# Top-k of a mixture-of-experts layer: one index search for three rounds of maxima

## The chip, the cores and the metric

The kernel runs on one core of a Trainium2 chip, in one launch. The metric is the device time of that launch in microseconds (us). The kernel before took 237.17, 237.39 and 248.97 us in three runs, with a median of 237.39 us. Lower is better.

Engine names: PE is the matmul engine (PEld its weight loads), DVE the vector engine, ACT the scalar engine, POOL the general-purpose engine; SP only issues DMAs here. Each engine runs its own instruction list in order and waits on semaphores.

## The reference, cut to what matters

16 images of 49 patches give 784 tokens of 192 values. A token embedding, a linear-attention layer and a layer norm make `h`; then comes a mixture of 16 experts in which each expert picks its own tokens, plus a shared expert, and a second layer norm:

```
scores = jax.nn.sigmoid(x @ gate_weight.T)               # 784 x 16
capacity = math.ceil(n / E * TOP_K)                       # 98
topk_score, topk_ids = jax.lax.top_k(scores.T, capacity)  # each expert: its 98 best tokens
xg = x[topk_ids]
gate = silu(einsum('ecd,efd->ecf', xg, Wg)); up = einsum('ecd,efd->ecf', xg, Wu)
out = einsum('ecf,edf->ecd', gate * up, Wd) * topk_score[..., None]
y = zeros((n, d)).at[topk_ids.reshape(-1)].add(out.reshape(-1, d))
y = y + silu(x @ Ws_g.T) * (x @ Ws_u.T) @ Ws_d.T          # shared expert
h = layernorm(h + y)
```

All of it is float32. For each expert the kernel needs the 98 largest logits and their token numbers; their order within the 98 does not matter.

## The kernel before, in words

The program has one instruction list per engine, written out by hand in the blocks `block.sync`, `block.tensor`, `block.scalar`, `block.gpsimd` and `block.vector`. The written order and the semaphores are the only schedule.

**Stages.** Embedding and attention run over eight tiles of 98 tokens. The last of them leaves the gate logits (`logits`, L494), which ACT copies into `rank_in` (`copy_logits`, L780): rows 0 to 31 hold the first 392 tokens, rows 32 to 63 the second 392. The gate weights are repeated, so rows 16 to 31 and 48 to 63 repeat rows 0 to 15 and 32 to 47. Then two things run side by side.

- DVE ranks. Thirteen rounds (`ROUNDS`) each take the eight largest of every row (`dve.max`, MAX8, L1245), find their column numbers (`find`, `dve.max_index`, L1240: a MATCH_VALUE_LOAD and a FIND_INDEX8), and write a copy of the row without them (`dve.match_replace`, L1250). The search of round n-1 stands between the MAX8 and the MATCH_REPLACE8 of round n. The row copies rotate through three buffers, `left(n)`. After the last round two instructions turn indices into token numbers (L1254, L1255) and raise `top_ready`.
- PE computes the shared expert (`shared`, L502, and `shared_down`, L522, for the first four tiles). ACT applies the activation (`silu_shared`, L786 and L787, six times), POOL multiplies gate and up (L997); DVE does the last of these products itself (L1259), after the ranking.

**Joining.** When PE is through with its part it runs seven filler matmuls, `keep_busy(7)` (L313), and waits for `top_ready`. It turns values and token numbers into columns (two transposes, L623 and L624), ACT copies them to `top_T` (L854), and a matmul with the reversing matrix `rev` (L627) puts the second half's list upside down. DVE compares the two lists place by place, keeps the larger (`pick`, L1265 to L1269) and writes the row numbers `row_i` (L1270). From these POOL gathers the tokens of the first experts (`gather`, L1005). Meanwhile PE does the other four `shared_down` tiles and one more filler.

**Experts.** For each of the 16 experts PE turns the gathered rows (L637), runs gate and up (`gate_up_low` L649, `gate_up` L657) and `down` (L670); DVE and ACT split the operands of `down` into two parts; POOL adds each result to `y_rows` in memory by row number (L1021). Five experts' weights fit into `w_sb`; the loads of the others wait for `down_done`. The end is a sum over seven banks and the second layer norm.

**Queues.** SP's list: input loads, the rows of `h` as they are made (L285, L286), `token_sb` (L288), then a wait for `base_added` (L290) and the store of the base of `y` (L291), then the later experts' weights (L295), the load of `y` (L298) and the output (L302).

Of the kernel before, what the change touches and what calls it, by code (L numbers as in the profile page):

```python
# [63 lines left out]
C_RTB = C_EPS + 1  # L64
C_N = C_RTB + NH * H

# [5 lines left out]
def build(nc, x, w_patch, w_proj, w_o, params, mu, consts, token_no, w_gate, w_exp, ws_gu, ws_d, out):  # L72
# [3 lines left out]
    with ExitStack() as ctx:  # L76
        def sb(name, shape, dt=F32):
            return ctx.enter_context(nc.sbuf_tensor(name, shape, dt))

        def sem(name):  # L80
            return ctx.enter_context(nc.semaphore(name))
# [11 lines left out]
        wsd_sb = sb("wsd_sb", [128, FSK, D])  # L93
        rank_in = sb("rank_in", [64, 3, HALF])

# [36 lines left out]
        def sproj(name, shape, dt=F32):  # L132
# [26 lines left out]
        up_s = sb("up_s", [128, SBUFS, HALF])  # L159
        top_val = sb("top_val", [48, 8 * ROUNDS])  # L160
        top_idx = sb("top_idx", [48, 8 * ROUNDS], U32)
        top_row = sb("top_row", [48, CAP])
        top_T = sb("top_T", [CAP, 2, 48])
        pick = sb("pick", [CAP, 5, E])
# [44 lines left out]
        r1_var, r1_std, r1_ready, h1_ready, h1T_psum, h1T_ready = (sem(n) for n in (  # L209
            "r1_var", "r1_std", "r1_ready", "h1_ready", "h1T_psum", "h1T_ready"))  # L210
        top_max, top_left, up_s_ready = sem("top_max"), sem("top_left"), sem("up_s_ready")
        w_in = [sem(f"w_in{n}") for n in range(WRING)]
# [40 lines left out]
        def of_tile(j):  # L253
            return slice(j * TT, (j + 1) * TT)

        def r_bank(j):
            return bank[6 + j % 2]
# [7 lines left out]
        def _(sp):  # L265
# [21 lines left out]

            sp.dma_start(token_sb[:, :], token_no).then_inc(tokens_in, 16)  # L288

            sp.wait_ge(base_added, 1)  # L290
# [15 lines left out]
        def _(pe):  # L306
# [4 lines left out]
            def keep_busy(n, b=2):  # L311
                for _ in range(n):
                    pe.matmul(bank[b][0:TT, 0:HALF], cst[:, 0:TT], cst[:, 0:HALF], start=True, stop=True)  # L313
# [306 lines left out]

            keep_busy(7)
            pe.wait_ge(top_ready, 1)
            pe.transpose(bank[3][0:CAP, 0:48], top_val[:, 0:CAP], ident[0:48, 0:48])  # L623
            pe.transpose(bank[3][0:CAP, 48:96], top_row[:, :], ident[0:48, 0:48]).then_inc(top_psum, 1)  # L624

            pe.wait_ge(topT_ready, 1)
            pe.matmul(bank[2][0:CAP, 0:2 * E], rev, top_T[:, :, 32:48], start=True, stop=True).then_inc(rev_psum, 1)  # L627
            for j in range(NT // 2, NT):
# [76 lines left out]
        def _(act):  # L705
# [71 lines left out]
            def copy_logits(j):  # L777
                act.wait_ge(logit_psum, j + 1)
                rows = slice(j // NH * 32, j // NH * 32 + 32)
                act.copy(rank_in[rows, 0, of_tile(j % NH)], r_bank(j + 1)[rows, D:D + TT]).then_inc(logit_ready, 1)  # L780

# [62 lines left out]
            def copy_base(j):  # L844
                act.wait_ge(shared_y, j + 1)
                act.copy(y_base[:, 0, j, :], bank[6 + j % 2][0:TT, 0:D]).then_inc(base_ready, 1)

            for m in range(2 * FSK):
                silu_shared(m)
                if FSK <= m < 2 * FSK - 1:  # L850
                    copy_base(2 * (m - FSK))
                    copy_base(2 * (m - FSK) + 1)
            act.wait_ge(top_psum, 1)
            act.copy(top_T[:, :, :].rearrange("p a b -> p (a b)"), bank[3][0:CAP, 0:96]).then_inc(topT_ready, 1)  # L854
            act.wait_ge(pick_ready, 1)
# [169 lines left out]
        def _(dve):  # L1025
            order = [0]

            def link(ins):

                order[0] += 1  # L1030
                ins.then_inc(v_order, 1)
                dve.wait_ge(v_order, order[0])
# [201 lines left out]

            def left(n):
                return rank_in[0:48, n % 3, :]

            def find(n):
                eight = slice(8 * n, 8 * n + 8)
                return dve.max_index(top_idx[:, eight], top_val[:, eight], left(n))  # L1240

            for n in range(ROUNDS):
                eight = slice(8 * n, 8 * n + 8)

                dve.max(top_val[:, eight], left(n)).then_inc(top_max, 1)  # L1245
                if n >= 1:
                    find(n - 1)
                if n < ROUNDS - 1:
                    dve.wait_ge(top_max, n + 1)
                    dve.match_replace(left(n + 1), top_val[:, eight], left(n), -3e38).then_inc(top_left, 1)  # L1250
                    dve.wait_ge(top_left, n + 1)
            dve.wait_ge(top_max, ROUNDS)
            link(find(ROUNDS - 1))
            link(dve.tensor_copy(top_row[:, :], top_idx[:, 0:CAP]))  # L1254
            dve.tensor_scalar(top_row[32:48, :], top_row[32:48, :], float(HALF), None, ALU.add).then_inc(top_ready, 1)  # L1255

# [5 lines left out]
            dve.wait_ge(rev_psum, 1)  # L1262
            va, ia = top_T[:, 0, 0:E], top_T[:, 1, 0:E]
            vb, ib = bank[2][0:CAP, 0:E], bank[2][0:CAP, E:2 * E]
# [72 lines left out]
def constants():  # L1337
# [5 lines left out]
    c[TT, C_TRI:C_TRI + TT] = 1.0  # L1343
    c[:CAP, C_REV:C_REV + CAP] = np.eye(CAP)[::-1]
    c[0:KB, C_SLO + KB:C_SLO + 128] = np.eye(KB)
# [67 lines left out]
```

## Time and profile before

| | |
|---|---|
| runs, us | 237.17, 237.39, 248.97 (median 237.39) |
| the profiled execution, us | 237.56 |
| its span, first to last instruction, us | 235.7 |
| mean granted TensorE clock | 0.991 |
| PE busy, share of the span | 92% |
| DVE, ACT, POOL busy | 63%, 42%, 37% |
| chain that ended last, by engine | PE 68%, DVE 21%, ACT 4%, DMA 3% |
| chain, lines of the ranking | L1245 3%, L1240 3%, L1250 3% |
| FIND_INDEX8 | 13, 0.552 us each |

The span is that of one profiled execution; what lies around it (237.56 less 235.7) is launch and end. A busy share is an average over the whole span, so the stages have to be read one by one. The chain of waits is followed back from the last instruction: at each step to what released it, or to the instruction before it on the same engine.

### The profile page before, as it was taken

How to read it: one execution, taken by the hardware profiler on the slowest of the kernel's cores; microseconds unless marked ns; L12 is line 12 of the kernel's file. 1: busy time of each engine (PE TensorE's matmuls, PEld its weight loads, DVE VectorE, ACT ScalarE, POOL GpSimd, SP SyncE). 2: the span in 40 equal slices, each digit the busy share in tenths (PEclk: the TensorE clock that was granted, in tenths of full speed). 3: DMA queues.
4: the chain of work that ended last, by engine and by line, in shares of the span. 5: the costliest groups of instructions: out<-in, count | busy, mean ns of one | idle time of the engine just before them, and what ended most of it. 6: DMA issues, size and time to landing. Idle time of an engine off the chain costs nothing.

```text
span 235.7 us, 5029 instructions
## 1 busy us (share of the span) xinstructions
PE 216.8 (92%) x1960; PEld 179.0 (76%) x1960; DVE 148.1 (63%) x351; ACT 100.1 (42%) x221; POOL 87.8 (37%) x110
## 2 busy tenths in 40 slices
PE   7999999888989999999986999999999999999950
PEld 3545555787878876576576999999999999999950
DVE  5353669989766651999829655555555555555472
ACT  2031573254444354633245554444445554445502
POOL 9020435786744210331066244342435434342000
PEclk9999999999999999999999999999999999999996
DMA  6999995000000011100012289999999999511403
GB/s 204 389 302 417 420 432 231 3 3 0 23 17 20 17 34 34 56 0 0 0 46 76 72 290 329 310 300 321 298 331 305 328 309 311 218 16 14 118 0 102
DMA packets 10343, 39.46 MB, mean 167 GB/s; under 512 B 2489, under 2 KB 6014, under 8 KB 8272
## 3 DMA queue, kind: packets, MB, share of 16 engines
q1 hardware_dynamic: 7614, 36.47, 42.7%
q0 software_dynamic: 2560, 2.66, 6.0%
q8 instruction: 16, 0.26, 0.5%
q14 instruction: 7, 0.06, 0.1%
q10 hardware_dynamic: 146, 0.01, 0.0%
HBM read 36.07 MB, written 3.06 MB: 166 GB/s over the span
## 4 chain that ended last, share of the span: by engine, by line
PE 68%; DVE 21%; ACT 4%; DMA 3%; issue 2%; ACTq 0%; SPq 0%; DVEq 0%; POOLq 0%
PE banks L657 18%; PE banks L670 11%; PE banks L649 10%; PE banks L365 5%; PE banks L322 4%; DVE top_val L1245 3%; DVE pT L1132 3%; DVE top_idx L1240 3%; PE banks L445 3%; DVE rank_in L1250 3%; PE banks L353 3%; PE banks L474 2%; DVE wd_lo L1286 2%; PE banks L333 2%; PE banks L494 2%
## 5 line engine op out<-in xcount | busy, mean ns | idle before, releaser
L657 PE MATMUL banks<-xT,w_sb 128*128 128x98 f32 x384 | 46.7, 278 | 0.0
L657 PEld LDWEIGHTS banks<-xT,w_sb 128*128 128x128 f32 x384 | 44.1, 192 | 1.5
L1021 POOL DMA_INDIRECT y_rows<-o_exp,row_i x14 | 22.3, 1596 | 47.8 <-DMA y_rows<-o_exp,row_i 37.7
L1286 DVE TENSOR_TENSOR wd_lo<-w_sb,wd_hi 128x1152 fp32r<-128x1152 f32 x16 | 25.0, 1565 | 16.9 <-ACT wd_hi L876 16.9
L870 ACT ACTIVATE silu_g<-banks 128x294 f32<-128x294 f32 x32 | 13.3, 417 | 42.3 <-PE banks L657 42.3
L1281 DVE TENSOR_TENSOR hidT<-silu_g,banks 128x294 f32<-128x294 f32 x32 | 14.6, 460 | 25.9 <-ACT silu_g L870 25.9
L649 PE MATMUL banks<-xT,w_sb 64*128 64x98 f32 x384 | 25.3, 278 | 2.3 <-DVE hidT L1281 1.8
L649 PEld LDWEIGHTS banks<-xT,w_sb 64*128 64x128 f32 x384 | 22.7, 187 | 4.1 <-issue 2.6
L1005 POOL DMA_INDIRECT xg<-h_rows,row_i x16 | 16.8, 1051 | 18.4 <-DVE row_i L1270 10.1
L876 ACT CAST wd_hi<-w_sb 128x1152 fp32r<-128x1152 f32 x16 | 18.4, 1153 | 6.5 <-PE banks L670 6.5
L445 PE MATMUL banks<-v,pT 98*98 98x96 f32 x192 | 18.4, 252 | 0.7 <-DVE mix L1144 0.7
L445 PEld LDWEIGHTS banks<-v,pT 98*98 98x98 f32 x192 | 17.2, 167 | 1.3 <-issue 0.8
L502 PE MATMUL banks<-h1T,wsgu_sb 96*128 96x392 f32 x48 | 17.3, 499 | 0.0
L910 POOL TENSOR_TENSOR qk<-rope_a,rope_b 98x384 f32<-98x384 f32 x8 | 8.0, 998 | 20.1 <-DVE rope_b L1072 20.1
L1291 DVE TENSOR_TENSOR hid_lo<-hidT,hid_hi 128x294 fp32r<-128x294 f32 x32 | 14.1, 466 | 1.5
L882 ACT CAST hid_hi<-hidT 128x294 fp32r<-128x294 f32 x32 | 13.8, 444 | 1.4 <-DVE hidT L1281 1.4
L502 PEld LDWEIGHTS banks<-h1T,wsgu_sb 96*128 96x128 f32 x48 | 8.7, 189 | 5.4 <-ACT up_s L787 0.3
L670 PE MATMUL banks<-wd_hi,hid_hi 128*98 128x192 f32 x96 | 12.1, 262 | 0.4 <-issue 0.4
L997 POOL TENSOR_TENSOR hsT<-silu_s,up_s 128x392 f32<-128x392 f32 x5 | 5.0, 1013 | 19.5 <-ACT up_s L787 19.5
L929 POOL TENSOR_TENSOR v<-vug,vcoef 98x192 f32<-98x192 f32 x24 | 11.9, 523 | 0.0
L1132 DVE TENSOR_TENSOR pT<-banks,cst 98x588 f32<-98x588 f32 x16 | 11.5, 762 | 0.3 <-PE banks L428 0.3
L365 PE MATMUL banks<-wproj_sb,h0TA 128*98 128x384 f32 (+1 forms) x32 | 11.7, 506 | 0.0
(168 smaller groups left out, 383.2 us busy)
## 6 DMA issues: line engine op xcount, KB each, us to landing
w_sb<-w_exp SPq DMA_DIRECT2D x16, 1728.0 KB, 7.8
x_sb<-x SPq DMA_DIRECT2D x6, 392.0 KB, 6.6
wproj_sb<-w_proj SPq DMA_DIRECT2D x2, 396.0 KB, 6.8
h_rows<-h SPq DMA_DIRECT2D x8, 73.5 KB
y_rows<-y_base SPq DMA_DIRECT2D x1, 588.0 KB
y<-y_rows SPq DMA_DIRECT2D x1, 588.0 KB, 4.1
wp_sb<-w_patch SPq DMA_DIRECT2D x3, 192.0 KB, 5.0
wsgu_sb<-ws_gu SPq DMA_DIRECT2D x1, 576.0 KB, 9.0
```

What stands on the lines that cost most here:

```text
L365: pe.matmul(bank[4 + 2 * q + b][0:TT, 0:cs], h0TA[:, of_tile(j)], wproj_sb[:, 0, w0:w0 + cs], start=False, stop=True).then_inc((qk_psum, v ...
L445: last = pe.matmul(bank[4 + g][0:TT, at:at + 6 * DH], pT[:, j % 2, h % HR, h // HR * TT:(h // HR + 1) * TT], v3[:, j % 2, h * 3 * DH:(h + ...
L502: last = pe.matmul(bank[4 * part + m % 2][:, 0:HALF], wsgu_sb[:, c, f0:f0 + 128], h1T[:, c, n * HALF:(n + 1) * HALF], start=(c == 0), stop ...
L649: pe.matmul(bank[2 * h + part][:, i * CAP:(i + 1) * CAP], w_sb[rows, e % WRING, WB + f0:WB + f0 + 128], xT[rows, e % 2, CAP:2 * CAP], star ...
L657: last = pe.matmul(bank[2 * h + part][:, i * CAP:(i + 1) * CAP], w_sb[:, e % WRING, WG + part * F + f0:WG + part * F + f0 + 128], xT[:, e ...
L670: last = pe.matmul(bank[5 + k][0:CAP, 0:D], hid[:, k, f // FH, f % FH * CAP:(f % FH + 1) * CAP], w[:, k, f * D:(f + 1) * D], start=(m == 0 ...
L876: act.copy(wd_hi[:, e % 2, :], w_sb[:, e % WRING, WD:WE]).then_inc(wd_hi_ready, 1)
L1005: pool.indirect_dma_start(xg[:, k, :], None, h1_dram, bass.IndirectOffsetOnAxis(ap=row_i[:, e:e + 1], axis=0)).then_inc(xg_in[k], 16)
L1021: pool.indirect_dma_start(y_dram, bass.IndirectOffsetOnAxis(ap=row_i[:, e:e + 1], axis=0), o_exp[:, e % 2, :], None, compute_op=ALU.add).t ...
L1132: dve.tensor_tensor(pT[:, i % 2, 2 * b:2 * b + 2, :].rearrange("p r (g t) -> p r g t", g=HG), banks[b][0:TT, :, 0:HG * TT].rearrange("p r ...
L1281: dve.tensor_tensor(hidT[:, h, :], silu_g[:, h, :], bank[2 * h + 1][:, 0:FH * CAP], ALU.mult)\
L1286: dve.tensor_tensor(wd_lo[:, e % 2, :], w_sb[:, e % WRING, WD:WE], wd_hi[:, e % 2, :].bitcast(F32), ALU.subtract).then_inc(wd_lo_ready, 1)
```

## The change

The search for the column numbers is no longer made in each round. DVE's MAX8 now writes its eight values behind the row it read (columns 392 to 399 of a 400-wide row), and `left(n)` gives the buffer of round n: for rounds n = 3c + 2 rows 0 to 63 of `top_set[:, c]`, for the others a buffer of `top_work`. When a round with n = 3c or 3c + 1 has its maxima, SP copies its 32 useful rows, values included, to rows 64 to 95 or 96 to 127 of `top_set[:, c]`: two DMAs of 16 rows each per round, 16 DMAs in all. One search `find(c)` over 128 rows then serves three rounds. `find(0)`, `find(1)` and `find(2)` stand in rounds 5, 8 and 11; after the last round come a search for round 12 alone, on 64 rows, and `find(3)`. So there are five searches in place of 13. Two instructions with the per-partition constant `second` (0 or 392) make token numbers.

The values and the token numbers now lie spread over 128 partitions. ACT gathers the values into `top_val` by two copies, after waiting for all maxima and all moved rows. PE brings values, and later token numbers, into columns by a helper `by_rank` of four small matmuls with pieces of the identity, which takes the place of a transpose; `rev` is permuted to the order in which they come out. The seven fillers in front of the top rows are gone: PE waits with nothing to do.

```diff
@@ sync
             sp.dma_start(token_sb[:, :], token_no).then_inc(tokens_in, 16)
+            for n in range(3 * CALLS):
+                c, k = divmod(n, 3)
+                if k < 2:
+                    sp.wait_ge(top_max, n + 1)
+                    for half in range(2):
+                        row = 64 + 32 * k + 16 * half
+                        sp.dma_start(top_set[row:row + 16, c, :], left(n)[32 * half:32 * half + 16, :])\
+                            .then_inc(top_moved[c], 16)
@@ common
+        def left(n):
+
+            c, k = divmod(n, 3)
+            if n == 0:
+                return rank_in
+            return top_set[0:64, c, :] if k == 2 else top_work[:, c % 2, k, :]
@@ tensor
-            keep_busy(7)
+            def by_rank(at, tops):
+                flat = lambda ap: ap.rearrange("p a b -> p (a b)")
+                both = ident[0:64, 0:64].rearrange("p (a b) -> p a b", a=2)[:, :, 0:E]
+                for k in range(2):
+                    rows = slice(64 + 32 * k, 96 + 32 * k)
+                    pe.matmul(bank[3][32 * k:32 * k + 32, at:at + 2 * E], flat(tops[rows, 0:CALLS, :]), ident[rows, rows],
+                              start=True, stop=True)
+                pe.matmul(bank[3][64:96, at:at + 2 * E], flat(tops[0:64, 0:CALLS, :]), both, start=True, stop=True)
+                return pe.matmul(bank[3][96:CAP, at:at + 2 * E], tops[0:64, CALLS, 0:CAP - 96], both, start=True, stop=True)
+
+            pe.wait_ge(top_vals, 2)
+            by_rank(0, top_val)
             pe.wait_ge(top_ready, 1)
-            pe.transpose(bank[3][0:CAP, 0:48], top_val[:, 0:CAP], ident[0:48, 0:48])
-            pe.transpose(bank[3][0:CAP, 48:96], top_row[:, :], ident[0:48, 0:48]).then_inc(top_psum, 1)
+            by_rank(2 * E, top_row).then_inc(top_psum, 1)
 
             pe.wait_ge(topT_ready, 1)
-            pe.matmul(bank[2][0:CAP, 0:2 * E], rev, top_T[:, :, 32:48], start=True, stop=True).then_inc(rev_psum, 1)
+            pe.matmul(bank[2][0:CAP, 0:2 * E], rev, top_T[:, 1:4:2, :], start=True, stop=True).then_inc(rev_psum, 1)
@@ scalar, after the six silu_shared
+            act.wait_ge(top_max, ROUNDS)
+            for c in range(CALLS):
+                act.wait_ge(top_moved[c], 64)
+            act.copy(top_val[:, 0:CALLS, :], top_set[:, :, HALF:HV]).then_inc(top_vals, 1)
+            act.copy(top_val[0:64, CALLS, :], left(ROUNDS - 1)[:, HALF:HV]).then_inc(top_vals, 1)
             act.wait_ge(top_psum, 1)
-            act.copy(top_T[:, :, :].rearrange("p a b -> p (a b)"), bank[3][0:CAP, 0:96]).then_inc(topT_ready, 1)
+            act.copy(top_T[:, :, :].rearrange("p a b -> p (a b)"), bank[3][0:CAP, 0:4 * E]).then_inc(topT_ready, 1)
@@ vector
-            def left(n):
-                return rank_in[0:48, n % 3, :]
-
-            def find(n):
-                eight = slice(8 * n, 8 * n + 8)
-                return dve.max_index(top_idx[:, eight], top_val[:, eight], left(n))
+            def find(c):
+                dve.wait_ge(top_moved[c], 64)
+                return dve.max_index(top_idx[:, c, :], top_set[:, c, HALF:HV], top_set[:, c, 0:HALF])
 
             for n in range(ROUNDS):
-                eight = slice(8 * n, 8 * n + 8)
-
-                dve.max(top_val[:, eight], left(n)).then_inc(top_max, 1)
-                if n >= 1:
-                    find(n - 1)
+                now = left(n)
+                dve.max(now[:, HALF:HV], now[:, 0:HALF]).then_inc(top_max, 1)
+                if n in (5, 8, 11):
+                    find(n // 3 - 1)
                 if n < ROUNDS - 1:
                     dve.wait_ge(top_max, n + 1)
-                    dve.match_replace(left(n + 1), top_val[:, eight], left(n), -3e38).then_inc(top_left, 1)
+                    dve.match_replace(left(n + 1)[:, 0:HALF], now[:, HALF:HV], now[:, 0:HALF], -3e38)\
+                        .then_inc(top_left, 1)
                     dve.wait_ge(top_left, n + 1)
             dve.wait_ge(top_max, ROUNDS)
-            link(find(ROUNDS - 1))
-            link(dve.tensor_copy(top_row[:, :], top_idx[:, 0:CAP]))
-            dve.tensor_scalar(top_row[32:48, :], top_row[32:48, :], float(HALF), None, ALU.add).then_inc(top_ready, 1)
+            dve.max_index(top_idx[0:64, CALLS, :], left(ROUNDS - 1)[:, HALF:HV], left(ROUNDS - 1)[:, 0:HALF])
+            link(find(CALLS - 1))
+            second = cst[:, C_SECOND:C_SECOND + 1]
+            dve.tensor_scalar(top_row[0:64, CALLS, :], top_idx[0:64, CALLS, :], second[0:64], None, ALU.add)
+            dve.tensor_scalar(top_row[:, 0:CALLS, :], top_idx[:, 0:CALLS, :], second, None, ALU.add).then_inc(top_ready, 1)
```

Not shown: the new buffers and semaphores, `rank_in` cut to one buffer of 400 columns, `CALLS = 4`, `HV = 400`, the constant column `second`, the permuted `rev`, and the slices of `top_T` in `pick`.

## Rows read from the trace of the kernel before

**Rows 1.** Busy time by stage: window, its length, busy us per engine, granted clock, DMA share
```profile
core 0: us, PE busy (x) PEld busy (x) DVE busy (x) ACT busy (x) POOL busy (x), PEclk, DMA share, GB/s
100.00:106.00 6.00, 6.00 (x26) 4.24 (x25) 5.86 (x19) 2.10 (x6) 2.02 (x2) 1.00 0.00 0
111.30:116.10 4.80, 4.79 (x15) 2.14 (x13) 4.66 (x15) 0.87 (x2) 0.00 (x0) 1.00 0.00 0
140.00:148.00 8.00, 8.00 (x91) 7.70 (x91) 4.87 (x10) 4.34 (x11) 2.55 (x2) 1.00 0.95 331
```

**Rows 2.** Chain of waits through the ranking: start, us, what
```profile
94.51 0.57 DVE top_val L1245
...
95.76 0.55 DVE top_val L1245
96.31 0.54 DVE top_idx L1240
96.85 0.55 DVE rank_in L1250
97.42 0.55 DVE top_val L1245
...
114.01 0.55 DVE top_val L1245
114.56 1.10 DVE top_idx L1240 x2
115.68 0.21 DVE top_row L1254
115.92 0.21 DVE top_row L1255
...
118.19 0.87 issue
119.06 2.90 DMA xg<-h_rows,row_i
```

**Rows 3.** Timeline, PE and ACT around the join: start, us, engine, line, operation
```profile
111.52 0.50 ACT L786 ACTIVATE silu_s<-banks 128x392 f32<-128x392 f32 x1 [2.32 <-PE banks L502]
...
111.91 0.48 ACT L787 COPY up_s<-banks 128x392 f32<-128x392 f32 x1
...
116.26 0.21 PE L624 MATMUL banks<-cst,top_row 48*98 48x48 f32 x1
116.50 0.24 ACT L854 COPY top_T<-banks 98x96 f32<-98x96 f32 x1 [4.11 <-PE banks L624]
...
116.79 0.36 PE L627 MATMUL banks<-top_T,cst 98*98 98x32 f32 x2 [0.33 <-ACT top_T L854]
...
116.99 4.12 PE L522 MATMUL banks<-wsd_sb,hsT 128*98 128x192 f32 x24
...
120.95 0.82 PE L313 MATMUL banks<-cst 128*98 128x392 f32 x2
```

**Rows 4.** Timeline, PE at the start of expert 1
```profile
129.31 1.58 PE L649 MATMUL banks<-xT,w_sb 64*128 64x98 f32 x24 [1.81 <-DVE hidT L1281]
...
130.82 2.92 PE L657 MATMUL banks<-xT,w_sb 128*128 128x98 f32 x24
```

**Rows 5.** Line L649: durations in ns, min, median and max of one pass
```profile
L649 PE MATMUL banks<-xT,w_sb x384: 272/272/348, 122.9 to 216.8; 64*128 64x98 f32 x192
```

**Rows 6.** Timeline of SP's DMA queue: one pair of issues
```profile
89.16 0.31 SPq L285 DMA_DIRECT2D h_rows<-h  x1
89.51 0.39 SPq L286 DMA_DIRECT2D h_rows<-h  x1
```

**Rows 7.** Timeline, start of the kernel: a 0.8 KB load and its waiter
```profile
1.15 0.53 ACTq L707 DMA_DIRECT2D mu_in<-mu  x1
...
3.19 2.79 DVE L1037 TENSOR_SCALAR tau<-par 98x12 f32<-98x12 f32 x1 [1.71 <-DMA mu_in<-mu]
```

**Rows 8.** Tile xg: DMA issue to landing, all 16 gathers
```profile
DMA to landing us min/median/max: 2.7/4.0/5.7
```

**Rows 9.** Busy time by stage, columns as in rows 1: two stretches with an idle PE
```profile
127.40:129.30 1.90, 0.10 (x2) 0.02 (x1) 1.90 (x3) 0.70 (x3) 0.17 (x1) 1.00 0.38 107
230.80:231.20 0.40, 0.00 (x0) 0.00 (x0) 0.40 (x2) 0.38 (x1) 0.00 (x0) 1.00 0.00 0
231.20:231.60 0.40, 0.00 (x0) 0.00 (x0) 0.40 (x3) 0.40 (x2) 0.00 (x0) 0.61 0.00 0
```

**Rows 10.** Timeline, PE at the end of the kernel
```profile
224.92 2.45 PE L701 MATMUL banks<-o_exp,place 98*112 98x192 f32 x14
```

More of the change, by code:

```diff
@@ L64 @@
 C_RTB = C_EPS + 1
-C_N = C_RTB + NH * H
+C_SECOND = C_RTB + NH * H
+C_N = C_SECOND + 1
+HV = HALF + 8
+CALLS = 4
 P_BA, P_BB, P_TAU, P_N = 0, 1, 2, 2 + H
@@ L93, in build @@
         wsd_sb = sb("wsd_sb", [128, FSK, D])
-        rank_in = sb("rank_in", [64, 3, HALF])
+        rank_in = sb("rank_in", [64, HV])
         attention = ctx.enter_context(ExitStack())
@@ L159, in build @@
         up_s = sb("up_s", [128, SBUFS, HALF])
[L160 to L163, printed above, removed]
+        top_set = sb("top_set", [128, CALLS, HV])
+        top_work = sb("top_work", [64, 2, 2, HV])
+        top_idx = sb("top_idx", [128, CALLS + 1, 8], U32)
+        top_val = sb("top_val", [128, CALLS + 1, 8])
+        top_row = sb("top_row", [128, CALLS + 1, 8])
+        top_T = sb("top_T", [CAP, 4, E])
         pick = sb("pick", [CAP, 5, E])
@@ L210, in build @@
             "r1_var", "r1_std", "r1_ready", "h1_ready", "h1T_psum", "h1T_ready"))
+        top_vals = sem("top_vals")
+        top_moved = [sem(f"top_moved{c}") for c in range(CALLS)]
         top_max, top_left, up_s_ready = sem("top_max"), sem("top_left"), sem("up_s_ready")
@@ L779, in copy_logits @@
                 rows = slice(j // NH * 32, j // NH * 32 + 32)
-                act.copy(rank_in[rows, 0, of_tile(j % NH)], r_bank(j + 1)[rows, D:D + TT]).then_inc(logit_ready, 1)
+                act.copy(rank_in[rows, of_tile(j % NH)], r_bank(j + 1)[rows, D:D + TT]).then_inc(logit_ready, 1)
             def silu_shared(m):
@@ L1262, in _ @@
             dve.wait_ge(rev_psum, 1)
-            va, ia = top_T[:, 0, 0:E], top_T[:, 1, 0:E]
+            va, ia = top_T[:, 0, :], top_T[:, 2, :]
             vb, ib = bank[2][0:CAP, 0:E], bank[2][0:CAP, E:2 * E]
@@ L1343, in constants @@
     c[TT, C_TRI:C_TRI + TT] = 1.0
-    c[:CAP, C_REV:C_REV + CAP] = np.eye(CAP)[::-1]
+    r = np.arange(CAP)
+    at = np.where(r < 96, r // 8 % 3 * 32 + r // 24 * 8 + r % 8, r)
+    c[at[::-1], C_REV + at] = 1.0
+    c[:, C_SECOND] = HALF * (np.arange(128) // np.where(np.arange(128) < 64, 32, 16) % 2)
     c[0:KB, C_SLO + KB:C_SLO + 128] = np.eye(KB)
```

## The prediction

> **What bounds the kernel now.** I read the busy time by stage first. The reader should see two kinds of stage [rows 1]. In the experts PE is busy all the time, so whatever starts the experts earlier moves the end by the same amount. Between 94.5 and 116 us PE and DVE are both full, but from 111.3 on PE's work is the seven fillers, which nobody needs. The chain of waits then says who is late: from 94.51 to 116.13 us it is DVE's ranking alone, round after round, and behind it the join, the row numbers, 0.87 us until POOL's gather, the gather, and expert 0 [rows 2]. So the stage to price ends with the reversing matmul L627, which starts at 116.79 us [rows 3]. Everything after it hangs on it: the picks, the gather, the base of `y`, the weight loads (released by `down_done`).
>
> **DVE: eight searches fewer.** The chain shows both kinds of round. The first has no search: its MAX8 starts at 94.51 and the next at 95.76, so 1.25 us. The next has one: 95.76 to 97.42, 1.66 us. Check: 94.51 + 1.25 + 11 x 1.66 = 114.02, and the last MAX8 is at 114.01 [rows 2]. A search is 0.54 us in the chain but costs the round only 0.41, because without it the MATCH_REPLACE8 waits for its own maxima instead. After the change nine rounds have no search and three have one: the last MAX8 starts at 94.51 + 9 x 1.25 + 3 x 1.66 = 110.74, which is 3.28 us earlier. Behind it stand two searches, as before, and two short instructions. Before, this tail takes 114.01 to 116.13, 2.12 us [rows 2]; I keep it, so the token numbers are ready at 112.86. That searches and maxima run over 128 or 64 rows in place of 48 I cost at nothing: the length of a row, 392, stays.
>
> **SP: sixteen copies.** An issue takes 0.31 to 0.39 us and a pair starts 0.35 apart [rows 6], so four issues, 1.4 us, fit into three rounds of 3.75 at least. The copies are behind the load of `token_sb` and ahead of the store of the base, which SP issues only when POOL has added it, after the gathers; nothing is queued late. The trace shows no transfer between SBUF rows with its landing. The nearest from below is a 0.8 KB load, issued at 1.15 and waited for until 3.19: 2.0 us. The gathers give 2.7 to 5.7, median 4.0, beside the weight loads [rows 7, 8]. I take 2.7, the value of an undisturbed gather, since the DMA share is 0.00 in this stage [rows 1]. The tightest copies are those of round 10: its MAX8 starts at 107.83 and takes 0.55, the second copy is issued at 108.75 and lands at 111.4. The last search wants it at 111.85 and ACT, as shown next, at 112.30. So the copies cost nothing up to a landing of about 3.1 us for DVE (which has 0.6 to spare) and 3.55 for ACT. The earlier searches have more room: round 5 reaches its search at 101.31, the copies of round 1 are issued by 96.66, so 4.65 us.
>
> **ACT: two copies and five waits, on the path.** These stand behind the six `silu_shared` and ahead of the copy to `top_T`, the sigmoid and the base copies, all of which need the top rows anyway. ACT's last `up_s` copy starts at 111.91, and one ACT instruction follows the other after 0.39 [rows 3]. So the first copy starts at 112.30. Each takes 0.24, as the similar copy L854 does, overlapping by 0.11 as those two do: done at 112.67. Here the new path leaves DVE: what arrives last are the values on ACT, because PE's shared part releases ACT only at 111.52.
>
> **PE: sixteen small passes for two transposes, and an idle stretch for the fillers.** A float32 matmul is two passes (L627 is one matmul, x2), so each `by_rank` is eight. Passes on parts of the array, L649, come every 0.057 us: 24 take 1.58, less 0.272 for the last one's own time, over 23 gaps. Full-array passes, L657, come every 0.115. Between the last L649 and the first L657 lie 0.20 us: the step between two shapes costs about 0.14 more than a step inside [rows 4, 5]. I take 0.057 and a 0.20 where the shape changes from 32 to 64 rows and back: a block takes 6 x 0.057 + 0.20 = 0.54 to its last start. First block: 112.70 to 113.24. Second: from 113.44 (later than the token numbers' 112.86, so DVE is not what PE waits for) to 113.98, plus 0.25 for the last result: 114.23. Copy L854, 0.24 with 0.03 ahead of it, and 0.05 to PE [rows 3]: L627 starts at **114.55, 2.24 us earlier**.
>
> The Trainium skill, in TensorEngine Tiling (Array Packing), section Tiling Modes, says that tiles of the array work independently and in parallel. By that the two 32-row matmuls of a block overlap, and the sum would be about 2.5 us in place of 2.24; the trace bears it out only for 64-row halves, where passes come twice as often.
>
> Bounds: with free passes PE waits for DVE, and L627 starts at 112.86 + 0.05 + 0.25 + 0.32 = 113.48, 3.3 us earlier. With 0.115 per pass each block takes 0.89: L627 at 115.27, 1.5 us earlier.
>
> **Sum.** DVE's 3.28 us are saved, 1.04 of it is given back to the values' way over ACT and PE, 2.24 remain. The product L1259 that DVE makes after the ranking moves up with it and is done before PE asks for it. After L627 all is as before. The profiled execution of 237.56 becomes 235.3; against the median of 237.39, which is 0.17 lower, 235.15, so **235.2**.
>
> **Rivals.**
>
> *All of the saving.* If the small passes nearly overlap and ACT's copies are done early, DVE is last again: 3.3 us, 234.1. For it: the bound above; against it: ACT's own order, which no pass can mend.
>
> *Late copies.* If a landing takes the gathers' median of 4.0 us [rows 8], ACT waits 0.45 longer: 1.8 us saved, 235.6. From 4.65 on, the search of round 5 stalls DVE too, and each further 0.1 us is paid twice. At 5.7: 1.05 there and 2.15 at the end, less 2.24: 238.3, 1.0 us slower than before. It breaks even where (L - 3.55) + (L - 4.65) = 2.24, at 5.2 us. For it: four landings in a row must all be in time, four times; against it: empty queues, and gathers of 4 us and more only beside the weight loads.
>
> *PE's clock falls; this one ends slower.* The granted clock is 1.00 in all these stages. Without fillers PE has nothing from its last shared pass, about 111.5, to 112.70, then sixteen thin passes, and dense work only from 114.55: 3.1 us of little work. If the clock goes to its lower level, 1.2 in place of 2.4 GHz, the stretch from L627 to the end of the next filler, 116.79 to 121.77 or 4.98 us, takes 9.96 [rows 3]; PE turns expert 0's rows at 124.5 and not at 122.0, and the end comes 2.5 us late: 239.9. If expert 0's two lines run at half rate too, 4.5 us more: 244.4. The point from which it decides can be bounded: in the trace 1.9 us with 0.10 us of PE work left the clock at 1.00, and after PE's last pass ended at 227.37 it held 1.00 until 231.2 and then fell, 3.9 us later [rows 9, 10]. So 3.1 us with sixteen passes in them lie below the only fall that I see. The Trainium skill, in TensorE: Matmul & The Clock Gate, section Why this matters for your kernels, warns against idle gaps of PE between bursts, which is what taking out the fillers makes; by it alone this rival would weigh more. The trace agrees that idleness drops the clock, and its only fall came later than this gap lasts, so I keep the chance small.
>
> *It does not do what it says.* Thirteen searches would be seen as thirteen FIND_INDEX8; the code has five, and I give this nothing.
>
> **How the numbers follow.** Forecast, 1.5 to 3.0 us saved: 0.60. All of it: 0.14. Late copies: 0.17. Clock: 0.07. Rest, such as a wait that I have not seen: 0.02. The likeliest gives 235.2. The range reaches from just under the full saving, 233.9, to 236.9, which takes in the dear passes and a landing of up to about 4.7 us; it leaves out the clock and the worst of the late copies, under 0.2. Two per cent, about what a measurement of this kernel can tell from no change, is 4.7 us, more than all that DVE can give: faster than 232.6 needs a gain that no row shows, 0.02. Slower than 242.1 needs the low clock to reach into expert 0, or a stall that I don't know: 0.03. Within: 0.95.
>
> **What would show it.** Five FIND_INDEX8; MAX8 starts 1.25 us apart, 1.66 in rounds 5, 8 and 11, the last at 110.7; no wait of a search for a DMA; DVE done at 112.9 with its token numbers, but PE's second block starting after its first and not after DVE; ACT's two copies starting at 112.3; L627 near 114.5; the granted clock 1.00 from 111 to 122 us; every later stage shifted by the same 2.2 us. Wrong would be: a MAX8 or search released by a DMA, an L522 of more than 4.2 us, a `by_rank` block of much more than 0.6 us, or a shift at L627 that the gather or the experts do not keep.

## The result and the profile after

The changed kernel took 234.91 us (median of 10 runs, 234.16 to 245.19) against 240.62 us for the kernel before (10 runs, 237.17 to 250.8). The ratio is **0.9863, 95% interval 0.9821 to 0.9905**: 1.4% faster, clear of no change, though under two per cent. Two later pairings gave 0.9806 (0.9688 to 0.9924) and 0.9816 (0.9732 to 0.9900). Both kernels also have executions of 239.5 us and more (e12 to e15 look into them), and since some of the kernel before are still in the ratios, shortest against shortest is the safer figure: 234.16 against 237.17 us, 1.3%.

The changed kernel is read here from its second trace (e1: 233.98 us, span 232.2); the first is of the execution of 245.19 us, with a granted clock of 0.50 from 121.7 to 135.4 us. Since the executions start a little apart, I count from the start of the first MAX8: 94.51 us before [rows 2], 94.00 in e1. From there to the end of the span it is 141.19 us before and 138.20 after: **2.99 us less**, of the 3.5 us by which the spans differ; the other 0.5 lies ahead of the ranking.

DVE's timeline in e1 (start, us, engine, line, operation), which answers to [rows 2]:

```profile
94.00 0.56 DVE L1279 MAX8 rank_in<-rank_in 64x8 f32<-64x392 f32 x1 [2.23 <-ACT rank_in L813]
...
95.25 0.56 DVE L1279 MAX8 top_work<-top_work 64x8 f32<-64x392 f32 x1
...
100.26 0.56 DVE L1279 MAX8 top<-top 64x8 f32<-64x392 f32 x1
...
100.80 0.55 DVE L1275 FIND_INDEX8 top_idx<-top 128x8 uint32<-128x392 f32 x1
...
101.92 0.56 DVE L1279 MAX8 top_work<-top_work 64x8 f32<-64x392 f32 x1
...
110.23 0.56 DVE L1279 MAX8 top_work<-top_work 64x8 f32<-64x392 f32 x1
...
112.17 0.23 DVE L1292 TENSOR_SCALAR top_row<-top_idx,cst 128x32 f32<-128x32 uint32 x1
```

Rounds without a search take 1.25 us and those with one 1.66; the last MAX8 starts 16.23 us after the first. The search on 128 rows takes 0.55 us like that on 48. None waits for a copied row: the copies land 1.9 us after their issue.

```profile
DMA to landing us min/median/max: 1.8/1.9/1.9
```

PE and ACT around the join in the same trace, which answers to [rows 3]:

```profile
111.41 0.48 ACT L820 COPY up_s<-banks 128x392 f32<-128x392 f32 x1
...
111.78 0.23 ACT L889 COPY top_val<-top 128x32 f32<-128x32 f32 x1
111.89 0.20 ACT L890 COPY top_val<-top_work 64x8 f32<-64x8 f32 x1
...
112.14 0.25 PE L649 MATMUL banks<-cst,top_val 32*32 32x32 f32 x4 [1.17 <-ACT top_val L890]
...
112.38 0.19 PE L651 MATMUL banks<-cst,top_val 64*32 64x32 f32 x1
...
112.50 0.25 PE L649 MATMUL banks<-cst,top_row 32*32 32x32 f32 x4
...
112.73 0.19 PE L651 MATMUL banks<-cst,top_row 64*32 64x32 f32 x1
112.98 0.21 ACT L892 COPY top_T<-banks 98x64 f32<-98x64 f32 x1 [0.89 <-PE banks L652]
...
113.24 0.36 PE L660 MATMUL banks<-top_T,cst 98*98 98x32 f32 x2 [0.32 <-ACT top_T L892]
...
113.44 5.80 PE L545 MATMUL banks<-wsd_sb,hsT 128*98 128x192 f32 x24
...
119.73 0.33 PE L670 MATMUL banks<-cst,xg 98*128 98x98 f32 x2
...
125.90 1.58 PE L682 MATMUL banks<-xT,w_sb 64*128 64x98 f32 x24 [0.73 <-DVE hidT L1318]
```

The reversing matmul (now L660) starts 19.24 us after the first maxima, 22.28 before: 3.04 us earlier. Then something happens that no row of before shows: the four `shared_down` tiles (L545) take 5.80 us in place of 4.12. The windows of this trace (columns as in [rows 1]) say why:

```profile
114.00:114.50 0.50, 0.50 (x5) 0.50 (x4) 0.42 (x3) 0.49 (x1) 0.00 (x0) 1.00 0.00 0
114.50:115.00 0.50, 0.50 (x4) 0.46 (x3) 0.50 (x2) 0.49 (x2) 0.00 (x0) 0.61 0.00 0
117.00:118.00 1.00, 1.00 (x5) 0.90 (x4) 0.00 (x0) 0.00 (x0) 0.98 (x1) 0.50 0.34 100
118.00:119.00 1.00, 1.00 (x8) 1.00 (x7) 0.00 (x0) 0.32 (x1) 0.70 (x1) 0.99 0.33 82
```

The granted clock goes to 0.50, 1.2 GHz, at about 114.6 us and is back by 118. PE turns expert 0's rows 25.73 us after the first maxima, only 1.77 earlier than before (27.50). And yet expert 1 begins 31.90 after them and not 34.80 [rows 4], 2.90 earlier, as does everything behind it. So 1.1 of the 1.3 us that PE had lost between the reversing matmul and expert 0 came back. Whose work ended last there stands in the timeline of POOL and DVE in e1,

```profile
120.73 3.43 POOL L1049 TENSOR_TENSOR y_base<-y_base,h 98x1536 f32<-98x1536 f32 x1 [0.19 <-ACT y_base L879]
...
121.80 3.58 DVE L1323 TENSOR_TENSOR wd_lo<-w_sb,wd_hi 128x1152 fp32r<-128x1152 f32 x1 [6.14 <-ACT wd_hi L914]
```

and in that of the kernel before:

```profile
124.12 3.45 POOL L1011 TENSOR_TENSOR y_base<-y_base,h 98x1536 f32<-98x1536 f32 x1
124.13 4.67 DVE L1286 TENSOR_TENSOR wd_lo<-w_sb,wd_hi 128x1152 fp32r<-128x1152 f32 x1 [4.92 <-ACT wd_hi L876]
```

In both `wd_lo` ends 1.2 us behind POOL's addition, whenever it began. PE's wait for `hidT` at expert 1, 1.81 us before [rows 4] and 0.73 here, is the end of that. The Trainium skill, in SBUF — State Buffer, section SBUF: two separate sides, says that VectorE and GpSimd share a pair of ports, and that one holds it for its whole instruction against a VectorE operation with two SBUF inputs; the two rows agree.

### The profile page after: what moved, and what is told of

Read it like the earlier page. It is cut to its first block, busy times and chain, and to the rows that moved or that the text cites. A ratio compares the mean times of both kernels' runs of the same rounds, so it can differ in the third digit from the quotient of the medians.

```text
span 243.0 us, 5033 instructions
## 1 busy us (share of the span) xinstructions
PE 220.3 (91%) x1960; PEld 184.4 (76%) x1960; DVE 143.9 (59%) x335; ACT 100.2 (41%) x223; POOL 90.3 (37%) x110
## 4 chain that ended last, share of the span: by engine, by line
PE 66%; DMA 14%; DVE 11%; ACT 3%; issue 3%; POOL 1%; ACTq 0%; SPq 0%; DVEq 0%; POOLq 0%
PE banks L690 15%; PE banks L703 9%; DMA y_rows<-o_exp,row_i 8%; PE banks L682 7%; PE banks L525 6%; DMA xg<-h_rows,row_i 5%; PE banks L388 5%; PE banks L345 4%; DVE pT L1170 3%; PE banks L468 3%; PE banks L376 2%; PE banks L497 2%; PE banks L356 2%; PE banks L545 2%; PE banks L517 2%
## 5 line engine op out<-in xcount | busy, mean ns | idle before, releaser
L690 PE MATMUL banks<-xT,w_sb 128*128 128x98 f32 x384 | 51.4, 295 | 0.0
L690 PEld LDWEIGHTS banks<-xT,w_sb 128*128 128x128 f32 x384 | 48.6, 208 | 1.6 <-issue 0.2
L1059 POOL DMA_INDIRECT y_rows<-o_exp,row_i x14 | 25.1, 1796 | 55.8 <-DVE o_exp L1335 36.4
L1323 DVE TENSOR_TENSOR wd_lo<-w_sb,wd_hi 128x1152 fp32r<-128x1152 f32 x16 | 24.3, 1516 | 14.3 <-ACT wd_hi L914 14.3
L682 PE MATMUL banks<-xT,w_sb 64*128 64x98 f32 x384 | 26.7, 288 | 1.0 <-ACT xT L902 0.5
L682 PEld LDWEIGHTS banks<-xT,w_sb 64*128 64x128 f32 x384 | 24.0, 197 | 2.9 <-issue 1.6
L703 PE MATMUL banks<-wd_hi,hid_hi 128*98 128x192 f32 x96 | 12.6, 269 | 0.4 <-issue 0.4
L1335 DVE TENSOR_SCALAR o_exp<-banks,score 98x192 f32<-98x192 f32 x16 | 6.6, 414 | 10.7 <-DMA y_rows<-o_exp,row_i 8.4
L703 PE MATMUL banks<-wd_lo,hid_hi 128*98 128x192 f32 x96 | 11.7, 260 | 0.0
```

The costliest lines, as they stand in the source:

```text
L682: pe.matmul(bank[2 * h + part][:, i * CAP:(i + 1) * CAP], w_sb[rows, e % WRING, WB + f0:WB + f0 + 128], xT[rows, e % 2, CAP:2 * CAP], star ...
L690: last = pe.matmul(bank[2 * h + part][:, i * CAP:(i + 1) * CAP], w_sb[:, e % WRING, WG + part * F + f0:WG + part * F + f0 + 128], xT[:, e ...
L703: last = pe.matmul(bank[5 + k][0:CAP, 0:D], hid[:, k, f // FH, f % FH * CAP:(f % FH + 1) * CAP], w[:, k, f * D:(f + 1) * D], start=(m == 0 ...
L1059: pool.indirect_dma_start(y_dram, bass.IndirectOffsetOnAxis(ap=row_i[:, e:e + 1], axis=0), o_exp[:, e % 2, :], None, compute_op=ALU.add).t ...
L1323: dve.tensor_tensor(wd_lo[:, e % 2, :], w_sb[:, e % WRING, WD:WE], wd_hi[:, e % 2, :].bitcast(F32), ALU.subtract).then_inc(wd_lo_ready, 1)
```

## The experiments

Each was timed beside the kernel before; a ratio is to that. "From the maxima" is the time from the first MAX8 to the end of the span, 141.19 us before and 138.20 in e1.

**e1, the changed kernel again.** No edit.

> The changed kernel once more, timed in pairs with the one before, and for a trace without a stretch at the low clock. Theory (the searches): DVE's eight searches, 3.28 us, come through nearly whole, since the sixteen small passes take 0.7 us in all and not 1.5; the reversing matmul starts 3.0 us earlier and the end moves by the same: 234.3 us, ratio 0.987. Rival (given back later): the gather of expert 0 lands later after its issue (3.67 us in the first trace, 2.90 before), and only 2.2 us of the 3.0 reach the experts: 235.2 us.

Measured: 233.98, 234.07 and 234.56 us, and three of 240.38 to 241.57; ratio 0.9806 (0.9688 to 0.9924); reversing matmul 3.04 us earlier, end 2.99. The theory's sizes hold. The rival's late gather is not in this trace (3.0 us); PE was late at expert 0 by its clock, and that cost next to nothing at the end (0.05 us of the 3.04).

**e2, thirteen searches again.**

```diff
                 if n in (5, 8, 11):
                     find(n // 3 - 1)
+                elif 1 <= n < ROUNDS - 1:
+                    old = left(n - 1)
+                    dve.max_index(top_more[:, :], old[:, HALF:HV], old[:, 0:HALF])
```

> The changed kernel with a search of the previous round's buffer put back into the eight rounds that lost theirs; its results are not used. Thirteen searches again. Theory (the searches): each costs its round 0.41 us, the last maxima come 3.3 us later, the reversing matmul 3.2 us later, 237.4 us, as before the change. Rival (fillers and the new join made the gain): DVE is 3.3 us later but had room, the time stays within 1 us of the changed kernel.

Measured: 237.80 to 239.41 us for the six shortest; ratio 1.0018 (0.9945 to 1.0090). PE's timeline (first MAX8 at 94.20):

```profile
114.65 0.25 PE L650 MATMUL banks<-cst,top_val 32*32 32x32 f32 x4 [3.48 <-ACT top_val L891]
...
115.91 0.32 PE L650 MATMUL banks<-cst,top_row 32*32 32x32 f32 x4 [0.83 <-DVE top_row L1296]
...
116.79 0.54 PE L661 MATMUL banks<-top_T,cst 98*98 98x32 f32 x2 [0.32 <-ACT top_T L893]
```

The reversing matmul comes 22.59 us after the maxima, 3.35 later than in e1. The whole gain hangs on the eight searches; the rival falls. The end comes 142.30 us after the maxima, 0.93 later than in e3 although the reversing matmul is there at nearly the same time. Here the clock is low already at the second block and the reversing matmul (0.54 us in place of 0.36), L546 takes 6.46 us, and POOL's addition, which needs ACT's copies of PE's results, waits 0.82 us for them: this fall is not free.

**e3, the seven fillers back.**

```diff
+            keep_busy(7)
             pe.wait_ge(top_vals, 2)
```

> The changed kernel with the seven fillers back in front of the first block of small matmuls. Theory: they take 4.6 us from about 111.2 to 115.8 on the trace's scale and the values are ready at 112.3, so PE, which works in order, brings the top rows 3.3 us late and the gain is gone: 237.5 us. The fillers had to go with the searches. Rival (PE idle there anyway, or the clock gains by fillers): under 1 us later than the changed kernel.

Measured: 237.78 and 237.80 us at the shortest; ratio 1.0023 (0.9947 to 1.0098); from the maxima 141.37; mean clock 0.991. PE's timeline:

```profile
111.04 4.77 PE L336 MATMUL banks<-cst 128*98 128x392 f32 x14
115.74 0.25 PE L649 MATMUL banks<-cst,top_val 32*32 32x32 f32 x4
...
116.84 0.36 PE L661 MATMUL banks<-top_T,cst 98*98 98x32 f32 x2 [0.32 <-ACT top_T L893]
```

PE gets to the values 21.51 us after the maxima (94.23 here), 3.4 later than in e1, and the gain is gone. Taking the fillers out is a necessary half of the change.

**e4, the kernel before without its fillers.**

```diff
-            keep_busy(7)
             pe.wait_ge(top_ready, 1)
```

> The kernel before without its seven fillers, nothing else changed. Theory: they end where DVE ends, so they cost nothing and taking them out gains nothing; PE idles 4.7 us. If the clock holds, 237.4 us, no change. Rival (the clock): the only fall in the trace before came 3.9 us after PE's last pass, so 4.7 us of idleness lowers the clock in front of the shared part's end and expert 0: 2.5 to 7 us slower, 240 to 244.

Measured: 237.66 to 240.67 us in ten of twelve, none under 237.6; ratio 1.0010 (0.9952 to 1.0068). The windows of its trace, and two rows of PE's timeline (first MAX8 at 96.38):

```profile
114.00:116.00 2.00, 0.00 (x0) 0.00 (x0) 1.93 (x7) 0.27 (x1) 0.00 (x0) 0.93 0.00 0
116.00:118.00 2.00, 0.00 (x0) 0.00 (x0) 1.92 (x7) 0.00 (x0) 0.00 (x0) 0.50 0.00 0
122.00:124.00 2.00, 2.00 (x12) 1.94 (x12) 0.00 (x0) 0.34 (x2) 1.41 (x2) 0.86 0.18 50
```
```profile
118.04 0.32 PE L622 MATMUL banks<-cst,top_val 48*98 48x48 f32 x1 [4.68 <-DVE top_row L1254]
...
119.12 5.80 PE L522 MATMUL banks<-wsd_sb,hsT 128*98 128x192 f32 x24
```

The clock falls in the 4.68 us that PE waits, and L522 takes 5.80 us in place of 4.12. All twelve executions have a mean granted clock of 0.966 to 0.975; undisturbed ones of the kernel before have 0.989 to 0.991. The theory was wrong on the clock. The rival was right on the fall, but of its 2.5 to 7 us the end shows 0.43 (141.62 from the maxima): most of PE's lateness disappears behind POOL's addition here too, which waits only 0.16 us for ACT.

**e5 to e8, the clock and the addition apart and together.** One filler fits into the microsecond that PE is idle ahead of the small matmuls (e5). The addition of the base is cut in two, and its first half made in POOL's idle time ahead of the row numbers (e6; e8 is the same in the kernel before). e7 has both edits. Not shown: SP stores the base only when both halves are added (`base_added` 2 in place of 1).

```diff
 e5, e7
+            keep_busy(1)
             pe.wait_ge(top_vals, 2)
 e6, e7, e8
+            def add_base(j0, j1):
+                pool.wait_ge(base_ready, j1)
+                pool.tensor_tensor(y_base[:, 1, j0:j1, :], y_base[:, 0, j0:j1, :], h1[:, j0:j1, :], ALU.add)\
+                    .then_inc(base_added, 1)
+            add_base(0, NT // 2)
             pool.wait_ge(h1_out, 32 * NT)
...
-            pool.wait_ge(base_ready, NT)
-            pool.tensor_tensor(y_base[:, 1, :, :], y_base[:, 0, :, :], h1[:, :, :], ALU.add).then_inc(base_added, 1)
+            add_base(NT // 2, NT)
```

> The changed kernel with one filler matmul (0.65 us) in the idle microsecond ahead of the first small matmuls. In the trace of the changed kernel the clock fell at 114.6 us, the four shared_down tiles took 5.80 us in place of 4.12, and yet the end came a full 2.9 us earlier. Theory (hidden): what ends last in front of expert 1 is POOL's addition of the base, 3.43 us, which holds up DVE's wd_lo; so even if the filler keeps the clock up, the end stays, 234.1 us. Rival (the clock is on the path): with the clock up the end moves by 1.3 to 1.7 us, 232.6.

> The changed kernel with POOL's addition of the base in two halves: tiles 0 to 3 as soon as they are there, in POOL's idle time before the row numbers, tiles 4 to 7 where all eight stood. Theory (hidden): the half that is left takes 1.7 us, wd_lo of expert 0 ends 1.7 us earlier, and PE's wait for DVE at expert 1 (0.73 us with the clock fallen) goes: 233.4 us. Rival (wd_lo is long for another reason, or POOL's early half slows the ranking): no gain, or later maxima.

> Both edits. Theory (two things end nearly together in front of expert 1, PE with its fallen clock and DVE behind POOL's addition): each alone gives 0 to 0.7 us, both together 1.5 to 2.0, 232.3 us, provided that one filler keeps the clock up. Rival (additive, or the filler does not hold the clock): 233.4.

> The kernel before with the addition in two halves and nothing else. There the clock is up and PE waits 1.81 us for DVE at expert 1. Theory: nearly all of that goes, 235.6 us, which shows that the stall belongs to both kernels and hid up to 1.8 us of PE's time in either. Rival (the wait has another cause): 237.2, no change.

| | shortest runs, us | ratio | from the maxima |
|---|---|---|---|
| e5 | 235.02, 235.10 | 0.9941 (0.9886 to 0.9996) | 141.34 (237.70 us) |
| e6 | 234.09, 234.14 | 0.9891 (0.9821 to 0.9962) | 137.64 |
| e7 | 233.09, 233.10, 233.53 | 0.9823 (0.9764 to 0.9882) | 136.72 |
| e8 | 235.51 to 236.80 (ten) | 0.9962 (0.9928 to 0.9995) | 140.01 |

*e5* held the clock through the `shared_down` tiles in its trace (4.12 us) and in the two shortest runs (mean 0.992), and these are no shorter than e1's but 1.0 us longer (no trace shows why). That speaks for the theory and against the rival's 1.3 us. But its trace shows another fall, behind a late gather:

```profile
120.10 0.39 PE L671 MATMUL banks<-cst,xg 98*128 98x98 f32 x2 [1.52 <-DMA xg<-h_rows,row_i]
...
123.73 4.90 PE L691 MATMUL banks<-xT,w_sb 128*128 128x98 f32 x24
```

*e6* shows the addition at work. POOL, DVE and PE in its timeline:

```profile
109.94 1.81 POOL L1040 TENSOR_TENSOR y_base<-y_base,h 98x768 f32<-98x768 f32 x1 [0.32 <-ACT y_base L879]
...
121.73 1.82 POOL L1040 TENSOR_TENSOR y_base<-y_base,h 98x768 f32<-98x768 f32 x1
...
122.54 2.24 DVE L1328 TENSOR_TENSOR wd_lo<-w_sb,wd_hi 128x1152 fp32r<-128x1152 f32 x1 [5.71 <-ACT wd_hi L914]
...
114.60 4.12 PE L545 MATMUL banks<-wsd_sb,hsT 128*98 128x192 f32 x24
...
120.42 0.39 PE L670 MATMUL banks<-cst,xg 98*128 98x98 f32 x2 [1.04 <-DMA xg<-h_rows,row_i]
...
126.50 1.58 PE L682 MATMUL banks<-xT,w_sb 64*128 64x98 f32 x24 [0.59 <-issue]
```

`wd_lo` ends 1.23 us behind the half that is left, and PE no longer waits for DVE at expert 1. From the maxima 0.56 us less than e1; the runs agree with e1's, so alone it is not a clear gain. But in this trace the clock holds at the join without a filler (L545 4.12 us), and it is a gather landing late that PE waits for. *e7*, PE in its timeline (first MAX8 at 94.28):

```profile
118.68 0.39 PE L671 MATMUL banks<-cst,xg 98*128 98x98 f32 x2 [0.18 <-DMA xg<-h_rows,row_i]
...
124.77 1.58 PE L683 MATMUL banks<-xT,w_sb 64*128 64x98 f32 x24 [0.59 <-ACT xT L903]
```

With both limits off, expert 1 begins 30.49 us after the maxima, 1.41 less than in e1, and the end follows: 1.48 less. The 0.92 us that it ends ahead of e6's trace are not the filler's, since the clock held in both: expert 0's rows came 24.40 us after the maxima here and 25.26 there. That the two limits end nearly together is told by the runs on this chip and not shown by a trace: the two shortest of e6 have a mean clock of 0.981 and 0.982 and gain nothing, nor does e5 with the clock up, while e7's three, 0.986 to 0.990, are 0.6 to 1.0 us shorter than e6's. *e8* gains 1.18 from the maxima, for 1.6 expected; PE's wait at expert 1 falls from 1.81 to 0.59 us and is then for ACT's copy of `xT`.

**e9, the changed kernel a third time, and e10, its second block twice.**

```diff
+            by_rank(2 * E, top_row)
             by_rank(2 * E, top_row).then_inc(top_psum, 1)
```

> The changed kernel a second time, for one more trace and for the pairing with the three below on one chip. Theory (the searches, end set by POOL's addition and DVE): from the first maxima to the end 138.2 us as in its second trace, whether the clock falls at the join or not; the undisturbed time 234.1 to 235.1. Rival (the clock decides): an execution whose clock stays up is over 1 us shorter from the first maxima on.

> The changed kernel with the second block of small matmuls (the token numbers) issued twice in a row. Theory: a block of eight passes costs PE 0.36 us and lies on the path, so the copy to top_T and all after it come 0.36 us later: reversing matmul 19.60 us after the first maxima, not 19.24. Rival (as predicted before the change ran): 0.74 us for a block with its changes of shape, 19.98.

e9: 234.25 to 235.46 us in five of seven, ratio 0.9816 (0.9732 to 0.9900). Its trace is one of the long executions (240.92): the gather late by 1.45 us of PE's idle time, then the clock at 0.50 in expert 0, so it can't say what the theory asked of it. Whether the clock at the join weighs on the time is seen better in the runs, though they don't tell where it fell: of the executions under 237 us in the three series, six with a mean clock of 0.982 took 233.98 to 234.50 us, six with 0.977 to 0.981 took 234.41 to 236.28, and five with 0.990 and above 234.39 to 235.14. None with the clock up is over 1 us shorter, as the rival would have it. e10 took 235.32 and 235.42 us at the shortest, ratio 0.9846 (0.9716 to 0.9976). Its PE timeline (first MAX8 at 94.58):

```profile
113.08 0.25 PE L649 MATMUL banks<-cst,top_row 32*32 32x32 f32 x4
...
113.44 0.25 PE L649 MATMUL banks<-cst,top_row 32*32 32x32 f32 x4
...
114.18 0.36 PE L661 MATMUL banks<-top_T,cst 98*98 98x32 f32 x2 [0.32 <-ACT top_T L893]
```

One block more is 0.36 us, and the reversing matmul comes 19.60 us after the maxima, as the theory had it.

**e11 and e12, e7 again, and e7 with three fillers behind the last `shared_down` tile.**

```diff
 e12
-            keep_busy(1, 0)
+            keep_busy(3, 0)
```

> The split addition and one filler once more, beside the changed kernel on the same chip. Theory: 136.7 us from the first maxima to the end, undisturbed 233.1 us, 1.0 to 1.5 us under the changed kernel. Rival: its lead was that of one execution, and on the same chip the two agree within 0.5 us.

> The same, with three fillers in place of one behind the last shared_down tile, where PE waits for expert 0's rows (the clock fell there, at 121.8 us, in the first trace of the changed kernel, after a gather that landed late). Theory: the two more matmuls, 1.3 us, end about 1 us after an early gather, so an undisturbed execution loses 0.9 to 1.1 us (234.1), but the clock no longer falls in front of expert 0 and executions of 240 us and more become rare. Rival (the fall is not PE's idleness there): as many long executions as without, and the 1 us lost.

e11: 232.64 and 233.97 us, then 236.13 to 246.19; ratio 0.9759 (0.9625 to 0.9894), beside e9's 0.9816 on the same chip. Its interval and e9's overlap; by the two shortest runs of each (232.64 and 233.97 against 234.25 and 234.43) and the trace of e7 it is the fastest version here, by 0.5 to 1.6 us. Its own trace, of the execution of 236.13 us, does not have the 136.7 us that were expected: expert 1 begins 30.58 us after the maxima, as in e7, but the end comes after 139.40, with the additions to `y_rows` and the load of `y` in the chain that ended last. e12: all six between 234.56 and 236.86, median 234.93, ratio 0.9854 (0.9769 to 0.9940); from the maxima 137.89, 1.17 more than e7, about as expected.

**e13 to e15, where the long executions come from.** The same three fillers in the changed kernel (e13), two (e14), and three in the kernel before (e15).

> The changed kernel with three fillers in place of one behind the last shared_down tile. Theory (PE idle in front of a late gather makes the long executions): none of 239.5 us and more; the undisturbed ones stay within 1 us of 234.3, because up to 1.1 us of PE's lateness there was hidden by POOL's addition. Rival (the long executions have another cause): about a quarter at 239.5 and more, as of the changed kernel so far.

> The same with two fillers: 0.65 us more, which ends about 0.4 us after an early gather has landed and well before a late one. Theory: few or no long executions, undisturbed 234.3. Rival: too little to hold the clock, a quarter of the executions long.

> The kernel before with three fillers behind its last shared_down tile. Two thirds of its executions so far took 239.5 us and more, many of them 240.5 to 241.3. Theory: the same fall at expert 0 makes them, so with fillers nearly all take 237.3 to 238.3. Rival: unchanged, half or more at 239.5 and above.

| on this chip | executions of 239.5 us and more | shortest, us | ratio |
|---|---|---|---|
| before | 13 of 23 (nine from 240.67 to 241.40) | 236.79 | |
| e15, before with three | 2 of 12 | 236.94 | 0.9994 (0.9950 to 1.0039) |
| e13, changed with three | 2 of 13 | 234.41 | 0.9915 (0.9865 to 0.9964) |
| e14, changed with two | 2 of 7 | 234.28 | 0.9883 (0.9814 to 0.9952) |

Traces of e14 and of e13, PE at expert 0 and a window behind it, in this order:

```profile
120.28 0.39 PE L670 MATMUL banks<-cst,xg 98*128 98x98 f32 x2 [0.83 <-DMA xg<-h_rows,row_i]
...
122.00:126.00 4.00, 4.00 (x29) 3.88 (x27) 3.58 (x1) 1.96 (x3) 2.78 (x1) 0.58 0.11 37
```
```profile
120.38 0.39 PE L670 MATMUL banks<-cst,xg 98*128 98x98 f32 x2
...
122.00:126.00 4.00, 3.87 (x42) 3.59 (x39) 3.50 (x1) 2.36 (x4) 2.86 (x1) 1.00 0.14 41
```

The first gather lands 4.2 us after its start in e14's trace and 4.0 in e13's, against 2.9 before [rows 2]. Where PE idles until then, the clock falls in expert 0 (e14); where it is kept busy, the clock holds (e13). In the kernel before the group around 241 us vanishes with the fillers, at no cost to the shortest, so for most of its long executions the theory holds. For the changed kernel it is not shown: 2 of 13 (and two more at 239.05 and 239.26) stand against 6 of 23 without them on other chips, and two fillers left 2 of 7. Nor does it hold for all: e13's trace is of an execution of 245.69 us with the clock at 1.00 until 184 us, in which a gather lands 9.0 us after its start and the additions to `y_rows` are late (PE waits 5.3 us, up to 185.5). Why these DMAs are late stays open.

## Why the prediction was right and wrong

235.2 us was forecast, in a range of 233.9 to 236.9, and called no change; 234.91 was measured, and the change is clear. By its steps:

- **DVE: right to the hundredth.** 1.25 and 1.66 us per round, last MAX8 after 16.23 us (forecast 16.23), token numbers ready after 18.40 (18.35). e2 takes it back whole.
- **SP's copies: right, with room to spare.** 2.7 us was taken for a landing, 1.9 measured. SP needs 0.59 us for most issues, not 0.31 to 0.39 [rows 6], and still keeps up.
- **ACT: right.** First copy 17.78 us after the maxima (17.79), both done after 18.09 (18.16).
- **PE's small passes: the step that failed.** "A block takes 6 x 0.057 + 0.20 = 0.54 to its last start", and another 0.20 between blocks: 0.74 from block to block. It is 0.36, and 0.23 to the last start. So of DVE's 3.28 us not 1.04 but 0.24 is given back, and the reversing matmul is 3.04 us earlier, not 2.24. The price came from passes of 64 rows by 128 columns, with 98 columns moving [rows 4, 5]; those of 32 by 32, with 32 moving, follow each other about twice as fast, and a step of 0.18 holds four of them together with the change of shape. The sentence of the Trainium skill on independent tiles (TensorEngine Tiling (Array Packing), section Tiling Modes) pointed the right way: in e1's trace the first two passes, on two tiles, start 0.01 us apart. My estimate from it, 2.5 us, went not far enough. The rival "all of the saving", with 3.3 us and 0.14, was nearest by the traces.
- **The fillers and the clock: mechanism right, chance wrong, price wrong.** I gave the fall 0.07. Of 17 executions of the changed kernel under 237 us, 12 have a mean clock of 0.977 to 0.982, about one fall's worth (e1's 3.4 us at half are 0.7% of the span); that it lies at the join is shown for e1 alone. There it comes after 2.3 us of little work (111.0 to 113.2, sixteen small passes in the second half), when L545 has run for 1.2 us: less than the 3.1 us that I had expected to be safe, and the 3.9 us of [rows 9, 10] was no bound. Yet the same sequence does not always bring it: in the six other traces with this join (the first one, e6, e9, e10, e13, e14; e10 with one block more) L545 took 4.12 us. The page of the Trainium skill that I weighed against it (TensorE: Matmul & The Clock Gate, section Why this matters for your kernels) was a better guide than my bound; e4 agrees. But the forecast's price, 2.5 us at the end, was wrong as well: in e1 L545 loses 1.68 and the end 0.05, while in e2, where the fall came earlier, it cost the end 0.9.
- **"Everything after it hangs on it": half right.** The end moved by 2.99 of 3.04, but not by way of PE. In front of expert 1 it was POOL's addition and DVE behind it that ended last, in both kernels (e6 and e8 show it); I took from [rows 4] only the pace of the passes and did not ask whose wait its 1.81 us were. It is what hid the fallen clock.
- **"Two per cent, about what a measurement of this kernel can tell from no change": wrong.** The interval was 0.4% to either side, 0.8 and 1.2 in the two later pairings. Against the 0.4 a forecast of 0.9% was a forecast of a gain, and calling it no change did not follow from it.

## What to carry to other kernels

When a chain of equal rounds sets the end, price a removed instruction by the distance between rounds with and without it (0.41 us), not by its duration (0.55), and then ask which engine is next: here ACT, behind the shared expert, and PE's small passes gave back 0.24 us of it. Filler matmuls have to be priced place by place: those in front of a result must go when the result comes earlier (e3), enough of them in front of a wait for a DMA can keep the clock for what follows (three in e13's trace and in e15's runs, not two in e14's trace), and both can be tried in one line. Before pricing a late engine, look for the wait behind it; in e1 a loss of 1.7 us of PE was nearly free because DVE stood behind POOL, and in e2 it was not, because POOL itself waited.

## What the runs showed of the hardware

- A search (FIND_INDEX8 over 392 columns) takes 0.55 us on 48 rows (before) and on 64 and 128 (e1) alike.
- PE's clock fell behind 2.3 us with little work (e1; behind the same work it held in six other traces), in a wait of 4.68 us (e4), and at expert 0 behind waits of only 0.83 to 1.52 us for the gather (e14, e9, e5), where ACT's copy adds 0.50 us of idleness. A wait of 0.98 us preceded a fall in the first trace of the changed kernel and in e10, one of 1.04 in e6 did not. What tells these apart is open.
- The same first gather landed 2.8 to 4.2 us after its start (2.8 in e7, 2.9 before, 3.0 in e1, 4.1 in e9, 4.2 in e5), with the same work around it.
- A DVE operation with two SBUF inputs that takes 1.36 us alone (the next `wd_lo` in e1) stood 3.58 to 4.67 us beside one POOL addition.
